# Attention tails by transposes, row maxima split on GpSimd, experts' values weighed three units before use

**Trace summary.** One profiled execution on the slowest core, in us unless ns is written; L12 is line 12 of the kernel. 1 busy time (PEld: TensorE's weight loads), 2 busy tenths in 40 slices (PEclk: granted clock), 3 DMA queues, 4 the chain that ended last, 5 costly groups with the idle time before them and its releaser, 6 DMA issues. The chain is left out here.

```text
span 9171.5 us, 112124 instructions
## 1 busy us (share of the span) xinstructions
PE 7695.1 (84%) x39828; PEld 3374.8 (37%) x39828; DVE 5763.3 (63%) x9354; ACT 4506.3 (49%) x5672; POOL 364.4 (4%) x565
## 2 busy tenths in 40 slices
PE   6666888998798889859886877878888799997999
PEld 4542222343322234336643333322233333442344
DVE  6756888444588854439954544589976667453455
ACT  6873777533277753443234333357763455433232
POOL 0000000000000000001100000000000111000000
PEclk7777999999799999969998998989999789898999
DMA  0001000110100011001111200210002100130023
GB/s 11 1 1 44 19 16 11 41 37 17 44 15 19 12 34 37 23 18 69 62 53 32 58 26 29 73 36 17 19 9 75 51 19 19 52 91 22 0 77 96
DMA packets 268721, 318.04 MB, mean 35 GB/s; under 512 B 114416, under 2 KB 149361, under 8 KB 266929
## 3 DMA queue, kind: packets, MB, share of 16 engines
q1 hardware_dynamic: 268208, 311.32, 11.5%
HBM read 279.97 MB, written 29.62 MB: 34 GB/s over the span
## 5 line engine op out<-in xcount | busy, mean ns | idle before, releaser
L1228 DVE TENSOR_REDUCE a_halves<-a_ring 128x1 f32<-128x512 f32 (+3 forms) x3840 | 2313.9, 658 | 390.9 <-PE a_ring L1067 280.2
L1212 ACT ACTIVATE a_prob<-a_s_ps 128x1024 f32<-128x1024 f32 (+3 forms) x1920 | 1811.1, 981 | 823.8 <-PE a_s_ps L1104 818.6
L1067 PE MATMUL a_ring<-a_ks,a_qs 51*128 51x512 bf16 (+3 forms) x3840 | 1069.7, 385 | 185.7 <-DVE a_halves L1228 159.6
L510 ACT ACTIVATE m_gated<-m_gate_ps,m_ba 128x512 f32<-128x512 f32 x896 | 615.8, 687 | 1195.0 <-PE m_gate_ps L443 1129.9
L463 PE MATMUL m_out_ps<-m_hid,m_wd 128*128 128x512 f32 x2048 | 1057.1, 601 | 45.0 <-DVE m_hid L651 44.2
L1120 PE MATMUL a_o_ps<-a_prob,v 128*9 128x512 f32 (+3 forms) x7680 | 979.0, 592 | 2.9 <-ACT a_prob L1212 1.4
L1104 PE MATMUL a_s_ps<-a_qs,a_ks 51*128 51x512 bf16 (+3 forms) x3840 | 742.4, 379 | 118.6 <-ACT a_qs L1190 56.9
L651 DVE TENSOR_TENSOR m_hid<-m_gated,m_wide 128x512 f32<-128x512 f32 x512 | 354.6, 693 | 504.3 <-PE m_out_ps L463 499.9
L638 DVE SCALAR_TENSOR_TENSOR m_hid<-m_up_ps,m_bb,m_gated 128x512 f32<-128x512 f32 x384 | 288.2, 751 | 489.9 <-PE m_up_ps L448 426.9
L463 PEld LDWEIGHTS m_out_ps<-m_hid,m_wd 128*128 128x128 f32 x2048 | 370.3, 190 | 525.6 <-issue 380.2
L1104 PEld LDWEIGHTS a_s_ps<-a_qs,a_ks 51*128 51x128 bf16 x3840 | 185.2, 93 | 997.4 <-ACT a_prob L1212 622.3
(11 more groups left out here) (470 smaller groups left out, 9955.1 us busy)
## 6 DMA issues: line engine op xcount, KB each, us to landing
m_wide<-m_in_dram SPq DMA_DIRECT2D x768, 128.0 KB, 3.0
m_wide<-m_in_dram SPq DMA_DIRECT2D x256, 256.0 KB, 3.3
s_cn<-c_rows SPq DMA_DIRECT2D x64, 512.0 KB, 3.6
heads<-i_part SPq DMA_DIRECT2D x192, 128.0 KB, 1.7
a_qs<-heads SPq DMA_DIRECT2D x768, 32.0 KB
a_ks<-heads SPq DMA_DIRECT2D x768, 32.0 KB
m_wa<-in_L_ffn_W SPq DMA_DIRECT2D x2, 2048.0 KB
m_wd<-in_L_ffn_W SPq DMA_DIRECT2D x2, 2048.0 KB
```

The source lines that it names most:

```text
L510: nc.scalar.activation(gated[0:part, u % (2 if glu else HELD), :], gate_ps[0:part, u % 2, :], ACT.Silu if glu else ACT.Relu, bias=bias).th ...
L1067: mm = nc.tensor.matmul(ring[:, (use + i) % 3, 0:keys], qs[rows, g, pair, q * 128:(q + 1) * 128], ks[rows, g, pair, kh * TB:kh * TB + keys ...
L1212: nc.scalar.activation(prob[:, step % 4, 2 * pair:2 * pair + 2, off:TB], s_ps[:, use % 2, :, off:TB], ACT.Exp, scale=SCALE).then_inc(s.s_r ...
L1228: V.reduce_max(halves[:, q // 4, j * 4 + q % 4, kh:kh + 1], ring[:, use % 3, 0:keys], AX.X).then_inc(s.ring_read, 1)
```

**Old kernel.**

| | us |
|---|---|
| time, median of 3 executions (lowest to highest) | 9166.74 (9163.15 to 9172.74) |
| the profiled execution's own time | 9173.22 |
| its span | 9171.5 |
| TensorE (PE) busy | 7695.1 (84%) |
| VectorE (DVE) busy | 5763.3 (63%) |
| ScalarE (ACT) busy | 4506.3 (49%) |
| GpSimd (POOL) busy | 364.4 (4%) |
| mean granted clock of TensorE | 0.916 of full speed |

**Reference program.**

```python
def attention(q, k, v, causal):            # 16 heads of 8, 1024 tokens
    scores = jnp.einsum('bhqd,bhkd->bhqk', q, k) / np.sqrt(8)
    if causal:
        scores = jnp.where(jnp.triu(jnp.ones((n, n), dtype=bool), k=1), mask_value, scores)
    attn = jax.nn.softmax(scores, axis=-1)
    return jnp.einsum('bhqk,bhkd->bhqd', attn, v)      # then @ w_o (+ b_o), added to x

# L0 ffn, experts: 8 of 512 columns, top 2, no up projection, relu
hid = jax.nn.relu(jnp.einsum('td,edf->etf', h, W1) + b1[:, None, :])
out_e = jnp.einsum('etf,efd->etd', hid, W2) + b2[:, None, :]
moe = jnp.einsum('etd,te->td', out_e, ew)              # ew: weights of the chosen experts, else 0

# L1 (8 of 128, top 2), L2 (16 of 64, top 4), L3 (32 of 64, top 8), each with a shared expert
h = silu(x @ gate) * (x @ up)
routed = jnp.einsum('te,teh->th', combine, jnp.einsum('tei,ehi->teh', h, down))
return routed + shared
```

**Patch.**

- Attention: `sums` and `spread` become transposes (`nc.tensor.transpose`) of 128x128 float32 blocks in place of products with the constant `total` and with the identity; the inversion picks its 16 columns from the transposed block, and `total` goes.
- Attention without a mask: of the five small operations that form and split the maxima, VectorE keeps the first, and the other four go to GpSimd. VectorE inverts the sums after the next maximum in its program, not ahead of it.
- Experts: TensorE's `down` comes two units later than before (LAG = TURN_AT + 9 for L0, + 6 for the others, where it was + 7 and + 4), while `weigh` stays at the unit where it was; the ring of weighed values grows from 2 to 4.

```diff
--- before.py
+++ after.py
@@ -325,7 +325,8 @@
     TURN_AT = {"L0": 7, "L1": 3, "L2": 5, "L3": 3}[kind]
     LOGITS_AT = TURN_AT + 2
     PER_UNIT = -(-STEPS // (NT - 4))
-    LAG = TURN_AT + (7 if kind == "L0" else 4)
+    EARLY = 3
+    LAG = TURN_AT + EARLY + (6 if kind == "L0" else 3)
     HELD = LAG + 2
     WIDE = 4 if F >= 128 else 6
     PARTS_OF_WIDE = max(1, 128 // F)
@@ -348,7 +349,7 @@
         route_ps = ps("route_ps", [128, TB])
         gated = sb("gated", [128, 2 if glu else HELD, TB])
         hid1 = sb("hid1", [128, HELD, TB]) if glu else None
-        hid = sb("hid", [128, 2, TB])
+        hid = sb("hid", [128, EARLY + 1, TB])
         rows = sb("rows", [E, 2, TB])
         wide_rows = sb("wide", [128, WIDE, TB])
         in_dram = nc.dram_tensor(f"{name}_in_dram", (2, E, TB), F32, kind="Internal").ap()
@@ -461,7 +462,7 @@
                 else:
                     pe.wait_ge(s.hid, weighed(u))
                 mm = nc.tensor.matmul(out_ps[:, b % 2, :], sd[:] if tile < 0 else wd[:, tile, :],
-                                      hid1[0:shared, u % HELD, :] if tile < 0 else hid[:, u % 2, :],
+                                      hid1[0:shared, u % HELD, :] if tile < 0 else hid[:, u % (EARLY + 1), :],
                                       start=(n == 0 and not has_down_bias), stop=(n == NT - 1))
                 mm.then_inc(s.out, 1)
 
@@ -643,12 +644,12 @@
                 if tile < 0:
                     return
                 dve.wait_ge(s.hid1 if glu else s.gated, u + 1)
-                if u >= 2:
-                    dve.wait_ge(s.out, u - 1)
+                if u >= EARLY + 1:
+                    dve.wait_ge(s.out, u - EARLY)
                 k = spread(u)
                 dve.wait_ge(wide_done[k % WIDE], 16 * PARTS_OF_WIDE * (k // WIDE + 1))
                 value = hid1 if glu else gated
-                V.tensor_tensor(hid[:, u % 2, :], value[:, u % HELD, :], wide_rows[:, k % WIDE, :],
+                V.tensor_tensor(hid[:, u % (EARLY + 1), :], value[:, u % HELD, :], wide_rows[:, k % WIDE, :],
                                 ALU.mult).then_inc(s.hid, 1)
 
             def add_output(b):
@@ -668,8 +669,8 @@
                     steps = routing(routing_at(u))
                 if glu and u < UNITS:
                     gate_up(u)
-                if u >= LAG - 1:
-                    weigh(u - LAG + 1)
+                if LAG - EARLY <= u < UNITS + LAG - EARLY:
+                    weigh(u - LAG + EARLY)
                 if u >= LAG + 2 and (u - LAG - 2) % NT == NT - 1:
                     add_output((u - LAG - 2) // NT)
                 for _ in range(PER_UNIT if turned_at(u + 2) is None else STEPS):
@@ -863,7 +864,6 @@
         nparts = sb("nparts", [128, 2, 16, PARTS], BF16)
         wo = sb("wo", [128, 4, 128])
         bo = sb("bo", [128, 1])
-        total = sb("total", [128, 4])
         ident = sb("ident", [128, 128])
         ident_bf = sb("ident_bf", [128, 128], BF16)
         zero_bf = sb("zero_bf", [128, TB], BF16)
@@ -1002,16 +1002,13 @@
         def _(pool):
             pool.memset(zero_bf[:], 0.0).then_inc(s.zeroed, 1)
             pool.memset(wo[:], 0.0).then_inc(s.zeroed, 1)
-            pool.memset(total[:], 0.0).then_inc(s.consts, 1)
             pool.memset(ident_bf[:], 0.0).then_inc(s.consts, 1)
             pool.memset(ident[:], 0.0).then_inc(s.consts, 1)
-            n = 3
+            n = 2
             if causal:
                 pool.memset(mask_q[:], 0.0).then_inc(s.consts, 1)
-                n = 4
+                n = 3
             pool.wait_ge(s.consts, n)
-            pool.affine_select(out=total[:], in_=total[:], compare_op=ALU.not_equal, fill=1.0, base=-DH,
-                               pattern=[[-32, 4]], channel_multiplier=1).then_inc(s.consts, 1)
             pool.affine_select(out=ident[:], in_=ident[:], compare_op=ALU.not_equal, fill=1.0, base=0,
                                pattern=[[-1, 128]], channel_multiplier=1).then_inc(s.consts, 1)
             pool.affine_select(out=ident_bf[:], in_=ident_bf[:], compare_op=ALU.not_equal, fill=1.0, base=0,
@@ -1034,15 +1031,33 @@
                 pool.affine_select(out=part, in_=part, compare_op=ALU.is_ge, fill=0.0, base=0,
                                    pattern=[[0, 4], [1, 128]], channel_multiplier=-1).then_inc(s.masked, 1)
 
+            def split_maxima(it):
+
+                pool.wait_ge(s.chain, it * 5 + 1)
+                if it >= 2:
+                    pool.wait_ge(s.rows, it - 1)
+                parts = nparts[:, it % 2]
+                nc.gpsimd.tensor_copy(parts[:, :, 0], nmax[:]).then_inc(s.chain, 1)
+                pool.wait_ge(s.chain, it * 5 + 2)
+                nc.gpsimd.tensor_tensor(nrest[:], nmax[:], parts[:, :, 0], ALU.subtract).then_inc(s.chain, 1)
+                pool.wait_ge(s.chain, it * 5 + 3)
+                nc.gpsimd.tensor_copy(parts[:, :, 1], nrest[:]).then_inc(s.chain, 1)
+                pool.wait_ge(s.chain, it * 5 + 4)
+                nc.gpsimd.tensor_tensor(parts[:, :, 2], nrest[:], parts[:, :, 1], ALU.subtract).then_inc(s.chain, 1)
+
+            if not causal:
+                split_maxima(0)
             for it in range(STEPS):
                 for kt in range(steps(it % 2)):
                     if it and 2 * kt > tail(it % 2)[0] and 2 * kt - 2 <= tail(it % 2)[0]:
                         invert_rows(it - 1)
                     if causal and kt // 4 == it % 2:
                         mask(it, kt)
+                if not causal and it + 1 < STEPS:
+                    split_maxima(it + 1)
             invert_rows(STEPS - 1)
 
-        CONSTS = 8 if causal else 6
+        CONSTS = 6 if causal else 4
 
         @block.tensor
         def _(pe):
@@ -1126,16 +1141,16 @@
                 pe.wait_ge(s.o_copied, it + 1)
                 bank_free(pe, use)
                 for q in range(4):
-                    mm = nc.tensor.matmul(ring[:, use % 3, 4 * q:4 * q + 4], o_sb[:, q * 128:(q + 1) * 128], total[:],
-                                          start=True, stop=True)
+                    mm = nc.tensor.transpose(ring[:, use % 3, q * 128:(q + 1) * 128], o_sb[:, q * 128:(q + 1) * 128],
+                                             ident[:])
                 mm.then_inc(s.ring, 1)
 
             def spread(it, use):
                 pe.wait_ge(s.inv_rows_ready, it + 1)
                 bank_free(pe, use)
                 for q in range(4):
-                    mm = nc.tensor.matmul(ring[:, use % 3, q * 128:(q + 1) * 128],
-                                          inv_rows[:, q * 128:(q + 1) * 128], ident[:], start=True, stop=True)
+                    mm = nc.tensor.transpose(ring[:, use % 3, q * 128:(q + 1) * 128],
+                                             inv_rows[:, q * 128:(q + 1) * 128], ident[:])
                 mm.then_inc(s.ring, 1)
 
             def project(it, use):
@@ -1239,7 +1254,11 @@
                     dve.wait_ge(s.rows, it - 1)
                 hs = halves[:, half, :, 0:1 if causal and half == 0 else 2]
                 parts = nparts[:, half]
+                if it:
+                    dve.wait_ge(s.chain, it * 5)
                 V.tensor_reduce(nmax[:], hs, AX.X, ALU.max, negate=True).then_inc(s.chain, 1)
+                if not causal:
+                    return
                 dve.wait_ge(s.chain, it * 5 + 1)
                 V.tensor_copy(parts[:, :, 0], nmax[:]).then_inc(s.chain, 1)
                 dve.wait_ge(s.chain, it * 5 + 2)
@@ -1253,7 +1272,8 @@
                 dve.wait_ge(s.ring, use + 1)
                 if it:
                     dve.wait_ge(s.inv_rows_ready, it)
-                V.reciprocal(inv[:], ring[:, use % 3, 0:16]).then_inc(s.inv_ready, 1)
+                turned = ring[:, use % 3, :].rearrange("p (q j r) -> p q j r", q=4, j=4)
+                V.reciprocal(inv[:].rearrange("p (q j) -> p q j", q=4), turned[:, :, :, DH]).then_inc(s.inv_ready, 1)
 
             def weigh(it, use):
                 dve.wait_ge(s.ring, use + 1)
@@ -1278,14 +1298,23 @@
 
             for m in range(issued(0, 0)):
                 maximum(m, m)
+            late = None
             for it in range(STEPS):
                 half = it % 2
                 for n in range(len(units(half))):
                     for m in range(issued(it, n), issued(it, n + 1)):
                         maximum(m, m + tails(it, n))
+                        if late is not None:
+                            invert(it - 1, late)
+                            late = None
+                    if late is not None:
+                        invert(it - 1, late)
+                        late = None
                     if it and n in tail(half):
                         use = issued(it, n + 1) + tails(it, n)
-                        if kinds[use] == "sums":
+                        if kinds[use] == "sums" and not causal:
+                            late = use
+                        elif kinds[use] == "sums":
                             invert(it - 1, use)
```

**After the run.** The edit saved 1.8% of the run time.

The kernel after takes 9003.83 us (median of 4 executions, 8999.05 to 9010.87), the kernel before 9165.15 us beside it: 161 us less, a ratio of 0.9823 with a 95% interval of 0.9806 to 0.984.

The account below looks back on a forecast made before the run. TensorE and VectorE were taken to bind together, each busy about 22.4 of 25 us in unmasked attention. 82 + 14 + 30 - 8 = 118 us less gave 9049 us; the forecast was 9045 us, range 8970 to 9115 us.

Parts of the forecast that it names:

- Both engines bind, and nearly all of 0.85 us a turn shows: Unmasked attention: TensorE and VectorE each lose about 0.85 us per turn; 96 turns give 82 us.
- savings at the sums (0.4 us) and at the spread (0.5 us): TensorE, per attention turn: transposes replace products of 1.03 us (sums) and 1.16 us (spread), saving 0.9 us together.
- The price of a transpose: TensorE in attention: 0.12 us per float32 transpose beyond the 0.27 us of one, so four cost about 0.62 us.
- The four operations on GpSimd have room: Unmasked attention: four chained operations, 0.84 us on VectorE, fit on GpSimd, which has until 1514.94 us, 6.3 us of room.
- The way to a slower kernel: GpSimd's operations take over 2 us each, TensorE waits in 96 turns: 9240 us; slower by over 0.2% given 0.06.
- The inversion later costs nothing: Unmasked attention: inverting the sums one maximum later was claimed to have no visible cost.
- Half of TensorE's saving in the masked layer: Masked attention: 32 turns save on TensorE alone, of which half was taken, 14 us.
- The experts: Expert layers: 30 us saved from TensorE's waits in L2, less 8 us for two more units of lag.
- The waits of 21.5 us for weighed values: TensorE's wait in one L2 expert stage; with two such stages and other kinds hardly waiting, 30 us was taken.
- the charge of 1 us a layer for two more units of lag: Experts: down products two units later cost about 1 us a stage, 8 us in all.

**Why the prediction was right in direction and short in size.**

**The main cause.** The kernel became 161 us faster because of three separate savings: 78 us in the unmasked attention layers, 38 in the masked one and 48.5 in the experts (from the traces, whose spans differ by 170.6 us). The largest is one join in each of 96 unmasked turns: VectorE weighs the output only after both TensorE's spread of the inverses and its own split of the maxima, which ran side by side. With only the products made transposes the turn stayed at 24.94 us, with only the split moved to GpSimd it was 24.72, and with both 24.22 against 24.96 before. 0.73 us times 96 turns is 70 us; the remaining 8 us are the layers' starts and ends and differences of clock. From the start of the weighing to the start of the next spread it is 23.52 or 23.53 us in each of these kernels, so the whole difference lies in this join. The medians show it too: the transposes alone took 50.7 us off, the split alone 12.8 and the experts' part alone 39.9, in sum 103 us, and all together 161. Of the 58 us between, the join explains 0.50 us in each of 96 turns, 48 us.

**Both engines bind, and nearly all of 0.85 us a turn shows (82 us forecast, 78 measured).** The size was right by the wrong reason, and this is the step that failed. Equal busy times of 22.4 of 25 us were read as two full engines. They are not: 0.9 us less work on TensorE alone shortened the turn by 0.02 us, and putting 0.4 us back on it left the turn at 24.22 us. The forecast, 118 us in all, fell short by the masked layer (24 us) and the experts (26), not here. It counted savings at the sums (0.4 us) and at the spread (0.5 us) alike. Only the second counts: at the sums the second of TensorE's next maxima starts 1.40 us after them in either kernel, since it waits for VectorE to empty a bank. At the join both branches shrank enough to bring the weighing 0.74 us forward, from 1.43 to 0.69 us behind the spread's start. That this came near 0.85 is luck.

**The price of a transpose (0.62 us for four).** Right: 0.63 and 0.66 us. The Trainium skill, "TensorE: Matmul & The Clock Gate", Part 4 (PE-mode transpose), has about 275 ns for one transpose of a 128x128 block of bfloat16 in a kernel. The trace has 273 ns for one of float32.

**The four operations on GpSimd have room.** Right: they took 1.1 us in a chain, 0.21 to 0.23 us each, and ended 5.3 us ahead of their reader. The way to a slower kernel, over 2 us each, was ten times off.

**The inversion later costs nothing.** Right; it also brings nothing (24.22 us a turn either way).

**Half of TensorE's saving in the masked layer (14 us forecast, 38 measured).** Mis-sized. TensorE is busy 92% of this layer, and the two groups of products cost it about 0.93 us a turn more than the transposes, 30 us in 32 turns. How much of the 38 us is that work is an estimate, since the clock differed too. Four kernels with masked attention as before (the kernel before, the split alone, and two with changes to the experts alone) took 706.1 to 725.7 us there, with 153 to 203 us at 1.2 GHz; three with both groups as transposes took 668.1 to 677.7 us, with 127 to 145 us. Without half of the time at 1.2 GHz the first are 623 to 630 us and the second 604 to 606, 21 us apart; with 0.38 us off for each us at 1.2 GHz, the slope among the first four, they are 26 us apart. So 21 to 26 us are work, well over half of the 30. The rest came as clock: 24 us less at 1.2 GHz in the kernel after than before, 9 to 12 us between the two profiled executions. How the work splits between the sums and the spread stays open.

**The experts (22 us forecast net, 48.5 measured).** Mis-sized twice. The waits of 21.5 us for weighed values were read rightly. In the first L2 layer all 20.8 us of them went, and 6.7 us of waiting for the banks of the up projection came in; TensorE stood still 14.7 us less and was busy 4.2 us less. The two L2 layers together became 38.8 us shorter, where the forecast took 30. And the charge of 1 us a layer for two more units of lag was wrong in sign: the six other layers became 1 to 2 us shorter. They became longer, by up to 5 us, only where the weighing was moved two units later together with the down product. The mechanism is the distance: with weighing and down product both two units later, an L2 layer still took 233 us; with the down product two units later, the weighing where it was and the ring of four between them, 216.5.

**What to carry to other kernels.**

Two engines with equal busy shares need not both be full. Follow one period and find the join: of two branches that run side by side only the longer one counts, and an experiment with each half alone shows it, since the halves bring far less alone than together (here 0 and 0.23 us of 0.73). Work taken away just ahead of a wait for another engine brings nothing, as at the sums of the unmasked turn. And a ring that decouples two engines must be deep enough for the longest other work between producing and using; moving both ends together adds lag without adding distance.

**What the runs showed of the hardware.**

The granted clock in the masked layer differs between kernels in a way that busy time doesn't tell. With the sums as products and all else as in the kernel after, the layer had a clock of 0.84, 238 us at 1.2 GHz; with transposes it had 0.90 and 129 us, at nearly the same share of busy time (92% and 91%). In four executions the kernel with products was 60 us slower, of which an estimated 42 to 55 us are clock. A part of such a difference can come without any change in the layer's own code: four kernels whose masked code was the same had 153 to 203 us at 1.2 GHz there. The slow stretches are plain in single rows of before, the same sixteen matmuls at a granted clock of 1.00 (2.4 GHz throughout) and of 0.57 (most of it at 1.2 GHz):

```profile
7565.16 1.69 PE L1120 MATMUL a_o_ps<-a_prob,v 128*9 128x512 f32 x16
...
7591.04 3.28 PE L1120 MATMUL a_o_ps<-a_prob,v 128*9 128x512 f32 x16
```

The Trainium skill, "TensorE: Matmul & The Clock Gate", Part 4 (PE-mode transpose), says that the full clock does not engage for transposes and that they do not count as busy time of TensorE in the same way. By that, transposes in place of products would mean less clock; in this layer the clock was higher with them, so the rule alone does not explain these runs, and the cause stays open. In unmasked attention the clock was 0.96 or 0.97 over a layer in every kernel, 1.00 over 25 us with eight transposes in the kernel after, and nearly all turns of a kernel agreed to 0.02 us.
